# Handing the scale-back multiply of an fp8 quantisation from VectorE to GpSimd

**Profile.** One profiled execution on the slowest core, in us unless ns is written; L12 is line 12 of the kernel. 1 busy time (PEld: TensorE's weight loads), 2 busy tenths in 40 slices (PEclk: granted clock), 3 DMA queues, 4 the chain that ended last, 5 costly groups with the idle time before them and its releaser, 6 DMA issues.

```text
span 668.2 us, 9928 instructions; the slowest of 8 cores (660.6 to 668.2 us)
## 1 busy us (share of the span) xinstructions
PE 603.6 (90%) x3008; PEld 281.0 (42%) x3008; DVE 388.8 (58%) x585; ACT 375.5 (56%) x695; POOL 154.9 (23%) x78
## 2 busy tenths in 40 slices
PE   0299999999999999987899999999999999998975
PEld 0144444444444444433344444444444444443331
DVE  3223456656655664454467666675757576677773
ACT  1260333333343343378887777777878777775340
POOL 1000000000000000032053443535253444435520
PEclk9999999999999999999999999999999999999888
DMA  9981349669774453124024445446363545434223
GB/s 187 200 191 37 94 127 189 118 177 190 134 172 126 108 130 95 49 63 127 1 64 96 141 119 119 127 109 138 100 157 90 148 103 135 120 117 126 63 80 127
DMA packets 78917, 80.09 MB, mean 120 GB/s; under 512 B 64144, under 2 KB 64144, under 8 KB 77968
## 3 DMA queue, kind: packets, MB, share of 16 engines
q1 hardware_dynamic: 77568, 71.06, 40.7%
q0 software_dynamic: 1296, 8.39, 8.3%
HBM read 55.57 MB, written 16.78 MB: 108 GB/s over the span
## 4 chain that ended last, share of the span: by engine, by line
PE 77%; DVE 8%; DMA 5%; ACTq 2%; DVEq 2%; issue 2%; ACT 2%; SPq 0%
PE ffp L341 16%; PE att L331 15%; PE att L277 15%; PE mm L299 14%; PE mm L277 13%; DMA xr<-x 4%; PE kvp L308 2%; DVE xdb L482 2%; DVE y L480 2%; DMA ln_tm<-xdb 2%; DVEq L449 1%; PE ffp L286 1%; ACTq L602 1%; PE tr L263 1%; DVE small L474 1%
## 5 line engine op out<-in xcount | busy, mean ns | idle before, releaser
L341 PE MATMUL ffp<-wd_sb,ln_tm 128*128 128x512 bf16 x512 | 120.5, 390 | 11.0 <-DMA ln_tm<-xdb 9.5
L331 PE MATMUL att<-wk_sb,wv_sb 128*128 128x512 bf16 x512 | 120.8, 379 | 3.2 <-DVE wv_sb L531 3.2
L712 POOL TENSOR_TENSOR xr<-xr,kt 128x1024 f32<-128x1024 f32 x32 | 75.3, 2352 | 208.2 <-DVE wv_sb L531 188.6
L299 PE MATMUL mm<-lnT,wq_sb 128*128 128x512 bf16 x512 | 116.0, 379 | 0.0
L277 PE MATMUL mm<-wk_sb,lnT 128*128 128x512 bf16 x480 | 109.8, 382 | 0.0
L277 PE MATMUL att<-wv_sb,lnT 128*128 128x512 bf16 x480 | 109.7, 379 | 0.0
L708 POOL TENSOR_TENSOR xr<-xr,kt 128x1024 f32<-128x1024 f32 x32 | 75.4, 2359 | 121.2 <-DMA kt<-bffn 121.2
L466 DVE CAST vt<-att 128x512 bf16<-128x512 f32 x60 | 41.5, 691 | 96.7 <-PE att L277 96.7
L544 DVE SCALAR_TENSOR_TENSOR xr<-att,xr 128x1024 f32<-128x1024 f32 x32 | 39.2, 1224 | 100.4 <-PE att L331 100.3
L341 PEld LDWEIGHTS ffp<-wd_sb,ln_tm 128*128 128x128 bf16 x512 | 50.9, 100 | 76.0 <-issue 19.5
L331 PEld LDWEIGHTS att<-wk_sb,wv_sb 128*128 128x128 bf16 x512 | 49.9, 98 | 63.8 <-issue 4.5
(11 more groups left out here) (77 smaller groups left out, 556.9 us busy)
## 6 DMA issues: line engine op xcount, KB each, us to landing
xr<-x SPq DMA_DIRECT2D x64, 512.0 KB, 5.3
out<-xr SPq DMA_DIRECT2D x32, 512.0 KB, 4.0
l<-wf SPq DMA_DIRECT2D x8, 512.0 KB, 6.8
wv_sb<-wv POOLq DMA_DIRECT2D x2, 1024.0 KB, 18.9
wq_sb<-wq POOLq DMA_DIRECT2D x2, 1024.0 KB, 12.0
xr<-wp POOLq DMA_DIRECT2D x2, 1024.0 KB, 12.0
wk_sb<-wk POOLq DMA_DIRECT2D x2, 512.0 KB, 12.0
wk_sb<-wk POOLq DMA_DIRECT2D x1, 1024.0 KB, 17.4
```

The lines of the kernel that those rows point to most:

```text
L299: m = e.matmul(mm[i % 2], w_cols(wq, c, 128 * c8, 128), lnT[:, c * NTOK + st * 512:c * NTOK + (st + 1) * 512], start=(c == 0), stop=(c == 7))
L331: m = e.matmul(mm[2 + g], qs(8 * st + c)[:, (n % 4) * 128:(n % 4 + 1) * 128], w_half(wk, c, g), start=(c == 0), stop=(c == 7))
L341: m = e.matmul(kvp[g], xdT(n)[:, 128 * c:128 * (c + 1)], w_cols(wd, c, 512 * g), start=(c == 0), stop=(c == 7))
L712: e.tensor_tensor(xs2(n), xs2(n), bf_bc, ALU.add).then_inc(xf, 1)
```

**Timings so far.**

- time, median of 3 runs: 668.74 us (668.12 to 688.14)
- the profiled execution: time / span of its slowest core: 669.85 us / 668.2 us
- span of the cores: 660.6 to 668.2 us
- busy: PE / DVE / ACT / POOL: 603.6 / 388.8 / 375.5 / 154.9 us
- 340 to 610 us, busy: PE / DVE / ACT / POOL: 270.0 / 179.9 / 210.7 / 116.6 us
- 610 to 669 us, busy: PE / DVE / ACT / POOL: 41.2 / 37.5 / 16.4 / 18.6 us
- granted TensorE clock, 340:610 / 610:640 / 640:669: 1.00 / 0.89 / 0.90

**Computes.**

```python
# layer 0: x is (8, 4096, 1024), 16 heads of 64 channels
x = x + attn(layernorm(x))
x = x + ffn(layernorm(x))

# attn: q, k, v = LN(x) @ W_qkv.T
q = exp(-0.5 * q**2); k = exp(-0.5 * k**2)
kv = einsum('bhnd,bhne->bhde', k, v)
z = 1 / (einsum('bhnd,bhd->bhn', q, k.sum(axis=2)) + 1e-6)
out = einsum('bhnd,bhde,bhn->bhne', q, kv, z) @ W_proj.T + b_proj

# ffn: blocks of 32 channels, each with one scale
scales = max(max|block| / 7.5, 1e-30)
q = nearest_on_fp6_e2m3_grid(block / scales)
xd = q * scales            # the same for the weight: wd
out = xd @ wd.T + bias
```

**Modification.**

`y8` becomes two tiles, and the scales of the token tiles move to a new SBUF tile `s6b` with two sets. For a token tile `quant` now ends with the fp8 write, which signals `y8d`; the weight's quantisation stays whole on VectorE. GpSimd has a new function `xd_mult`, which it runs at the head of each of its iterations, ahead of the two bias additions. ScalarE's wait for the reuse of `l2` is now for `y8d`.

```diff
--- before.py
+++ after.py
@@ -52,7 +52,7 @@
     kt = sbt("kt", [128, 4 * D], BF16)
     vt = sbt("vt", [128, 4 * 8 * 130], BF16)
     l2 = sbt("l2", [128, 2 * D], F32)
-    y8 = sbt("y8", [128, D], FP8)
+    y8 = sbt("y8", [128, 2 * D], FP8)
     xdb = sbt("xdb", [128, 2 * D], BF16)
     sqb = sbt("sqb", [128, 2 * 512], F32)
     ksbd = sbt("ksbd", [128, 8 * 128], BF16)
@@ -70,6 +70,7 @@
     nb = sbt("nb", [128, 4], F32)
     ks = sbt("ks", [128, 8], F32)
     small = sbt("small", [128, 96], F32)
+    s6b = sbt("s6b", [128, 64], F32)
 
     bias_bc = kt[:].bitcast(F32)
     bp_bc, bf_bc = bias_bc[:, 0:D], bias_bc[:, D:2 * D]
@@ -122,6 +123,7 @@
     rs1 = sem("rs1")
     nr2 = sem("nr2")
     xq = sem("xq")
+    y8d = sem("y8d")
     fmm = sem("fmm")
     xtr = [sem("xtr%d" % i) for i in range(3)]
     rs2 = sem("rs2")
@@ -164,6 +166,12 @@
 
     def bn(n):
         return bn6[:, 12 * (n % 2):12 * (n % 2) + 12]
+
+    def y8s(n):
+        return y8[:, (n % 2) * D:(n % 2 + 1) * D]
+
+    def s6s(n):
+        return s6b[:, 32 * (n % 2):32 * (n % 2 + 1)]
 
     def sqs(i):
         return sqb[:, (i % 2) * 512:(i % 2 + 1) * 512]
@@ -469,17 +477,22 @@
 
 
 
-        def quant(src, dst, done, t):
-            am, s6, inv = t[:, 0:32], t[:, 32:64], t[:, 64:96]
+        def quant(src, dst, done, t, slot=None):
+            am, inv = t[:, 0:32], t[:, 64:96]
+            s6 = t[:, 32:64] if slot is None else s6s(slot)
             e.tensor_reduce(am[:], blk(src), AX.X, ALU.max, apply_absolute_value=True)
             e.drain()
             e.tensor_scalar(s6[:], am[:], 64.0 / 7.5, 64e-30, ALU.mult, ALU.max)
             e.drain()
             e.reciprocal(inv[:], s6[:])
             e.drain()
-            e.tensor_tensor(blk(y8[:]), blk(src), inv[:].broadcast_to([128, 32, 32]), ALU.mult, saturate=False)
-            e.drain()
-            e.tensor_tensor(blk(dst), blk(y8[:]), s6[:].broadcast_to([128, 32, 32]),
+            y = y8[:, 0:D] if slot is None else y8s(slot)
+            i = e.tensor_tensor(blk(y), blk(src), inv[:].broadcast_to([128, 32, 32]), ALU.mult, saturate=False)
+            if slot is not None:
+                i.then_inc(y8d, 1)
+                return
+            e.drain()
+            e.tensor_tensor(blk(dst), blk(y), s6[:].broadcast_to([128, 32, 32]),
                             ALU.mult).then_inc(done, 1)
 
         for n in range(7):
@@ -562,8 +575,8 @@
             if 1 <= n <= NT:
                 e.wait_ge(nr2, n)
                 if n >= 3:
-                    e.wait_ge(xtr[n % 3], 16 * (n // 3))
-                quant(l2s(n - 1), xds(n - 1), xq, tr[:, 0:192].bitcast(F32))
+                    e.wait_ge(xq, n - 2)
+                quant(l2s(n - 1), None, None, tr[:, 0:192].bitcast(F32), n - 1)
             if i < 64:
                 normalise_q(i)
                 normalise_q(i + 1)
@@ -618,7 +631,7 @@
             e.activation(nm[:, q:q + 1], rsum[:, q:q + 1], AF.Copy, bias=0.0, scale=-1.0 / D)
             e.drain()
             if n >= 2:
-                e.wait_ge(xq, n - 1)
+                e.wait_ge(y8d, n - 1)
             e.activation(l2s(n), xs2(n), AF.Square, bias=nm[:, q:q + 1], accum_out=ssq[:, q:q + 1])
             e.drain()
             e.activation(lv[:, q:q + 1], ssq[:, q:q + 1], AF.Ln, bias=eps5[:], scale=1.0 / D)
@@ -714,8 +727,17 @@
         e.wait_ge(bia, 32)
         for n in range(3):
             add_bp(n)
+        def xd_mult(n):
+            e.wait_ge(y8d, n + 1)
+            if n >= 2:
+                e.wait_ge(xtr[(n - 2) % 3], 16 * ((n - 2) // 3 + 1))
+            e.tensor_tensor(blk(xds(n)), blk(y8s(n)), s6s(n).broadcast_to([128, 32, 32]),
+                            ALU.mult).then_inc(xq, 1)
+
 
         for n in range(NT + 1):
+            if n >= 1:
+                xd_mult(n - 1)
             if n >= 1:
                 e.wait_ge(qzc, min(2 * n + 10, 64))
                 add_bf(n - 1)
```

**Forecast.** TensorE, busy without a gap from 340 to 610 us, absorbs the lateness there; its three end waits for transposes grow. 668.7 + 3.5 - 0.5 = 671.7 us; predicted 672 us, range 669 to 680.

**After the run.** The kernel now needs 0.93% more time.

After the change the kernel takes 675.68 us at the median against 668.74 us before. By the ratio to the kernel before, 1.0093 with a 95% interval of 1.0062 to 1.0125, it is slower by 0.9%, or about 6.2 us (0.0093 x 668.7). The loss is small, well within 2%, but clear of the noise. One run of the changed kernel took 775.79 us; disturbed runs like it are left out of the ratio.

The account below looks back on a forecast made before the run.

Parts of the forecast that it names:

- the end waits: After the last query chunks, TensorE's three waits for transposes, 9.5 us together, each grow by 1.2 us: 3.5 us.
- The length of the multiply: GpSimd's fp8 multiply, estimated at 2.35 us from its float32 addition, against 1.22 us on VectorE; handover adds 0.1 us.
- Absorbed in the steady part: From 340 to 610 us TensorE is busy without a gap; transposed tiles leaving 1.2 us later cost nothing there.
- The 2.2 us of slack: Steady part: transpose issued at 602.34, landing 2.8 us later, tile wanted at 607.31; slack 2.2 us against 1.2 us lateness.
- The sum: Whole kernel: 668.7 us before, plus 3.5 us of end waits, less 0.5 us at wv_sb waits, gives 671.7 us.
- The 0.5 us that VectorE's earlier second residual was to give back: At wv_sb waits: VectorE's earlier second residual gives perhaps 0.5 us back.
- The case for slower by over 2%: GpSimd's multiply needs 4 us or is held up beside VectorE's two-input multiplies: 668.7 + 14 + 9 = 692 us; chance 0.13.

**Why the prediction held, and which of its terms were off.**

The main cause: at the end of the kernel, once TensorE has no query chunks left to fill its time, the way from the fp8 write through the multiply and the transpose to the feed-forward matmuls sets the pace, and the change made that way 0.8 us longer for each tile. It did so because GpSimd multiplies in 1.91 us what VectorE multiplied in 1.22, plus 0.1 us of handover. TensorE's waits for the transposed tiles grew by 3.9 us in the mean of the cores, and its matmuls there ran slower by another 1.7 us. With GpSimd multiplying only the last six of 32 tiles the kernel lost 5.5 us, beside 6.2 us with all 32; with those six back on VectorE it lost 1.7 us; with the old kernel merely delayed by 0.9 us in those six tiles it lost 5.3 us.

- The direction and the place were right. The prediction said that a busy TensorE absorbs the lateness in the steady part and that the end waits grow. From 340 to 610 us TensorE was busy for 269.3 of 270 us after the change, and nearly all of the loss is behind that stretch. It gave 672 us with a range of 669 to 680. The time is 675.68 us, 6.2 us above before by the ratio where 3.0 us were forecast: the range held, but the loss was twice the forecast one.
- The length of the multiply was overrated: 2.35 us was taken from a float32 addition, and 1.91 us was measured. A tile leaves 0.8 us later and not 1.2.
- The end waits were sized nearly right, but by luck: three waits growing by 1.2 us each were forecast as 3.5 us (the product is 3.6), and 3.9 us were measured as the mean growth over the cores. On the slowest cores before and after, each of the three end waits grew by 0.8 us, which gives 2.4 us. Another 0.5 us is a wait near 598 us that was new on seven of eight cores. About 1.0 us is left. In the profiled executions the first transpose of the end, issued near 613 us, took 3.8 us to land before (2.7 or 2.8 on three cores, 4.2 to 4.6 on five) and 4.9 us after, as means of the cores, which is of that size; with one execution of each it is not shown that the change caused it.
- "Absorbed in the steady part" was right for nearly every tile and failed where the slack was reckoned from the median landing. The 2.2 us of slack took a landing of 2.8 us, while up to 4.6 us stood beside it. On the slowest core of the kernel before, the transpose issued at 591.55 us took those 4.6 us and was in time by 0.4 us; with the tile 0.8 us late, TensorE waited there.
- The missing term was the clock. The sum counted a longer wait as only the wait. In the changed kernel 16 matmuls took 5.30 us behind a wait of 2.88 us and 3.61 us behind one of 0.69 us, with the granted clock at 0.83 in the 10 us from 620 us. Over the cores that is about 1.7 us, and 2.8 us in the kernel with the delay on VectorE, where it was about half of the loss.
- The 0.5 us that VectorE's earlier second residual was to give back did not come. TensorE's waits for the z multiplies grew from 3.2 to 3.6 us. Ahead of the last such wait VectorE now starts its two z multiplies 1.3 us sooner after the start of the fp8 write, but the pair takes 2.48 us beside GpSimd's multiply and not 0.75, so that it ends 0.4 us later.
- The case for slower by over 2% named the right collision, VectorE's two-input multiplies beside GpSimd's multiply, but it expected GpSimd to be held up. VectorE was: it lost 1.7 us a tile on the two z multiplies where 1.22 us had been taken off it, so that it ended busier than before, 396.0 us against 388.8. In the steady part this cost the kernel little: with the z multiplies as slow as that and only the last six tiles back on VectorE, the loss was 1.7 us, and TensorE's waits for z multiplies were 3.2 us as before. With the z multiplies moved behind the second residual they fell from 1.28 to 0.88 us each, and the kernel still lost 5.9 us. (The prediction's sum for this case is also off by a little: end waits longer by 2.9 us overdraw 2.2 us of slack by 0.7 us and not 0.6.)

What is left open: why the transposes issued near 592 and 613 us take 4 to 5 us to land on most cores in every kernel, why a wait of 2 to 3 us is followed by slower matmuls on one core and not on the next, and why the waits at the end vary from core to core.

**What to carry to other kernels.**

Taking 1.22 us a tile off an engine that had room gained nothing here. Ask first whether the moved operation lies on a chain that something waits for, and look at the last tiles by themselves, since the pipeline has less other work there to hide behind. The same slower engine cost little for most tiles and much for the last few: 26 of 32 tiles on GpSimd cost 1.7 us, the last six 5.5 us. Reckon slack from the slowest landing that the trace shows as well as from the median. When a wait of TensorE grows, price the slower matmuls behind it as well.

**What the hardware showed beyond what was expected.**

- GpSimd multiplies 128x1024 fp8 values by a broadcast float32 scale into bf16 in 1.91 us, faster than it adds two float32 tiles of that size (2.35 us). The Trainium skill, page "GPSIMD Engine Reference", section "Performance versus the Vector engine", puts a two-input GpSimd operation on float32 at 1.96 times VectorE's time; here the float32 addition took 2.35 us against 1.22 us for VectorE's residual of the same size (one of whose inputs is in PSUM), a ratio of 1.9, and the fp8 multiply 1.91 against 1.22, only 1.6.
- A z multiply of 0.42 us took up to 2.15 us beside GpSimd's multiply, while GpSimd's own took 1.91 to 1.96 us in all 32 tiles. VectorE's second residual, with one input in PSUM, kept its 1.22 us beside it.
- A longer wait of TensorE can cost more than itself, and its length alone does not decide. A wait of 2.03 us in the kernel before was followed by 16 matmuls in 5.30 us, one of 1.71 us on a core with tiles 26 to 31 on VectorE by 16 in 3.61 us, and so was one of 2.86 us on a core of the changed kernel.
- The transposes issued near 592 and 613 us took 3.8 to 5.2 us to land on most cores in every kernel, against a median of 2.7 to 3.0 us.
